# Group 6's attention behind group 7's gate, and another way to the last scores

## The edit

The transposes of group 6's softmax (`p2_turn`), its attention product (`attend`) and its result on VectorE leave the last step and go into `back`: the transposes behind the first product of group 7's gate, the copy of them ahead of the gate's exponential on ScalarE, the attention in two halves behind `outp_part(g, 3, 1)`, and the result in two halves of two samples on VectorE, one ahead of `mix1(g, 0)` and one ahead of `max2(g, one(3))`. The half of samples 2 and 3 goes to another PSUM bank (`attend_bank`).

For group 7, GpSimd adds x2 and the stage's embedding once (`q_last`), and the first product of the scores takes that sum in place of the embedding. `mix1` then begins from share0 in place of x2, so that x3_last holds all three shares; the scores' product with share0 is gone. In the rows of x3 (`rows_of_x2`, `rows_of_mix`) the first product takes x2 in place of share0 and stands earlier. The sums of the exponentials of samples 2 and 3 are accumulated by ScalarE, as those of 0 and 1 were, and `sum_last` on VectorE is gone. In the order of `back`, `outp_part(g, 1, 1)` goes ahead of `outp_part(g, FC - 1, 0)`. In the last step group 5's transposes go behind the next hidden chunk and its result goes ahead of `hidden_low` of chunk 9.

```diff
...
+        def attend_bank(g, b):
+
+            return acc_of(fixed(NG - 1), EX - 1) if before_last(g) and b >= GS // 2 else back_bank(g, b)
+
         def side_slot(g):
...
-            return (kb, acc_of(g, EX - 2), acc_of(g, EX - 1), fb)[b]
+            return (kb, acc_of(g, EX - 2), kb, fb)[b]
...
             def back(g):
-                pass
+
+                pool.wait_ge(x2_sb, GS * (g.n + 1))
+                pool.wait_ge(ld_emb[side_slot(g)], 16 * GS * (side_turn(g) + 1))
+                nc.gpsimd.tensor_tensor(q_last[:], x2t[g.p][:], emb_in[side_slot(g)][:], ALU.add).then_inc(qlast_sb, 1)
...
                 nc.scalar.copy(x3n[:, b, :], rows_bank(g, b)[:, b, :]).then_inc(x3n_sb, 1)
-
-            def exp_last(g, b):
-
-                act.wait_ge(nmax2_sb, GS * g.n + b + 1)
-                nc.scalar.activation(p2[:, b, :], back_bank(g, b)[:, b, :], ACT.Exp,
-                                     bias=nmax2[:, b:b + 1]).then_inc(p2_sb, 1)
...
                                 exp2(g)
-                            if c == 10:
+                            if c == 10 and not last(gm):
                                 copy_p2t(g)
...
             def back(g):
+                copy_p2t(fixed(g.n - 1))
                 gate((g,))
...
                 copy_rows(g, 0)
-                exp_last(g, 2)
+                exp2(g, one(2))
                 copy_p2t(g, one(1))
-                exp_last(g, 3)
+                exp2(g, one(3))
                 copy_rows(g, 1)
...
-            def result(g):
-                dve.wait_ge(pv_ps, GS * (g.n + 1))
-                nc.vector.tensor_tensor(out_sb[:, bass.ds(g.n * GS, GS), :], back_bank(g, 0)[:], x3t[g.p][:],
-                                        ALU.add).then_inc(out_rdy, GS)
+            def result(g, samples=ALL):
+                dve.wait_ge(pv_ps, GS * g.n + samples.stop)
+                nc.vector.tensor_tensor(out_sb[:, bass.ds(g.n * GS + samples.start, count(samples)), :],
+                                        attend_bank(g, samples.start)[:, samples, :], x3t[g.p][:, samples, :],
+                                        ALU.add).then_inc(out_rdy, count(samples))
...
+                dve.wait_ge(share0_sb, b + 1)
                 nc.vector.scalar_tensor_tensor(out=x3_last[:, b, :], in0=eo[:, g.p, 1, b, :], scalar=weight(g, b, 1),
-                                               in1=x2t[g.p][:, b, :], op0=ALU.mult, op1=ALU.add).then_inc(mix1_sb, 1)
+                                               in1=share0[:, b, :], op0=ALU.mult, op1=ALU.add).then_inc(mix1_sb, 1)
...
-            def sum_last(g, b):
-                dve.wait_ge(p2_sb, GS * g.n + b + 1)
-                nc.vector.tensor_reduce(sum2[:, b:b + 1], p2[:, b, :], AX, ALU.add).then_inc(sum_sb, 1)
-                dve.wait_ge(sum_sb, b - 1)
-
-            def rec_last(g, b):
-                dve.wait_ge(p2_sb, GS * g.n + b + 1)
-                nc.vector.reciprocal(rec2[:, b:b + 1], sum2[:, b:b + 1]).then_inc(rec2_sb, 1)
+            def rec_last(g, samples):
+                dve.wait_ge(p2_sb, GS * g.n + samples.stop)
+                nc.vector.reciprocal(rec2[:, samples], sum2[:, samples]).then_inc(rec2_sb, count(samples))
...
                 for c in range(CH):
+                    if c == 9 and last(gm):
+                        result(backs[0])
                     if c >= FC:
...
                         norm2(backs[-1])
-                    if c == 9 and last(gm):
-                        result(backs[0])
                     if c == 10 and gf is not None:
...
                         stacked_v()
-                if backs:
+                if backs and not last(gm):
                     result(backs[-1])
...
             def back(g):
+                early, late_half = HALVES
                 gate1((g,))
...
                 gate3((g,))
+
+                result(fixed(g.n - 1), early)
                 mix1(g, 0)
...
                 mix2(g, 0)
+                mix1(g, 2)
                 mix2(g, 1)
-                mix1(g, 2)
                 max2(g, one(0))
                 mix2(g, 2)
+                mix1(g, 3)
                 max2(g, one(1))
-                mix1(g, 3)
                 mix2(g, 3)
-                rec_last(g, 0)
                 max2(g, one(2))
-                rec_last(g, 1)
+                rec_last(g, early)
+                result(fixed(g.n - 1), late_half)
                 max2(g, one(3))
                 result_last(g, 0)
-                sum_last(g, 2)
-                rec_last(g, 2)
                 result_last(g, 1)
-                sum_last(g, 3)
-                rec_last(g, 3)
+                rec_last(g, one(2))
                 result_last(g, 2)
+                rec_last(g, one(3))
                 result_last(g, 3)
...
                 for b in range(samples.start, samples.stop):
-                    m = nc.tensor.matmul(back_bank(g, b)[:, b, :], side_in[side_slot(g)][:, b, :], p2t[:, b, :],
+                    m = nc.tensor.matmul(attend_bank(g, b)[:, b, :], side_in[side_slot(g)][:, b, :], p2t[:, b, :],
                                          start=True, stop=True)
...
                     if early is not None:
+                        if c == 8:
+                            p2_turn(early)
                         if c == 5:
...
                             scores2(g)
-                        if c == 11:
+                        if c == 11 and not last(gm):
                             attend(g)
...
                         outp(gm, c - LAG)
-                    if early is not None and c == 7:
-                        p2_turn(early)
                     if g is not None:
-                        if c == 10:
+                        if c == 10 and not last(gm):
                             p2_turn(g)
...
             def back(g):
+                early, late_half = HALVES
                 for k in range(FC - 1):
...
                 outp_part(g, 0, 1)
+                outp_part(g, 1, 1)
                 outp_part(g, FC - 1, 0)
-                outp_part(g, 1, 1)
                 gate1((g,))
+
+                p2_turn(fixed(g.n - 1))
                 outp_part(g, 2, 1)
...
                 outp_part(g, 3, 1)
+                attend(fixed(g.n - 1), early)
+                pe.wait_ge(early_sb, 1)
+                attend(fixed(g.n - 1), late_half)
                 pe.wait_ge(ld_kt[side_slot(g)], 16 * (side_turn(g) + 1))
-                pe.wait_ge(ld_emb[side_slot(g)], 16 * GS * (side_turn(g) + 1))
+                pe.wait_ge(qlast_sb, 1)
                 for b in range(GS):
-                    nc.tensor.matmul(back_bank(g, b)[:, b, :], emb_in[side_slot(g)][:, b, :], kt[side_slot(g)][:, b, :],
+                    nc.tensor.matmul(back_bank(g, b)[:, b, :], q_last[:, b, :], kt[side_slot(g)][:, b, :],
                                      start=True, stop=False)
...
                 def scores_of_mix(b):
-                    pe.wait_ge(share0_sb, b + 1)
-                    nc.tensor.matmul(back_bank(g, b)[:, b, :], share0[:, b, :], kt[side_slot(g)][:, b, :],
-                                     start=False, stop=False)
                     pe.wait_ge(mix2_sb, b + 1)
...
+                def rows_of_x2(b):
+
+
+                    pe.wait_ge(*((out_rdy, GS * g.n + GS // 2), (gsh_sb, gated((g,))[0] + 1), (x3n_sb, 1),
+                                 (eo_sb, EX * (g.n + 1)))[b])
+                    nc.tensor.matmul(rows_bank(g, b)[:, b, :], x2t[g.p][:, b, :], ident[:], start=True, stop=False)
+
                 def rows_of_mix(b):
-                    if b == 0:
-
-                        pe.wait_ge(out_rdy, GS * (g.n + 1))
-                    nc.tensor.matmul(rows_bank(g, b)[:, b, :], share0[:, b, :], ident[:], start=True, stop=False)
+                    pe.wait_ge(mix2_sb, b + 1)
                     nc.tensor.matmul(rows_bank(g, b)[:, b, :], x3_last[:, b, :], ident[:],
...
+                rows_of_x2(0)
+                rows_of_x2(1)
                 scores_of_mix(0)
+                rows_of_x2(3)
+                rows_of_mix(0)
                 scores_of_mix(1)
-                rows_of_mix(0)
+                rows_of_mix(1)
+                turn_last(0)
                 scores_of_mix(2)
-                turn_last(0)
-                rows_of_mix(1)
                 turn_last(1)
+                attend_last(0)
                 scores_of_mix(3)
-                attend_last(0)
+                rows_of_x2(2)
                 rows_of_mix(2)
+                attend_last(1)
                 turn_last(2)
-                attend_last(1)
-                turn_last(3)
                 rows_of_mix(3)
                 attend_last(2)
+                turn_last(3)
                 attend_last(3)
...
```

More of the change, by code:

```diff
@@ L154, in build @@
         x3_last = sb("x3_last", [128, GS, S])
+        q_last = sb("q_last", [128, GS, S])
         x3n = sb("x3n", [128, GS, D])
@@ L178, in build @@
         kept_sb = sem("kept_sb")
+        qlast_sb = sem("qlast_sb")
         ld_subj = sem("ld_subj")
```

(4 more changed lines are left out.)

## The program it belongs to

```python
x = x + _L0(x)                       # masked, position-weighted pooling
x = x + W[subject] @ x + b[subject]  # -> x2
# experts: eo by the selected weights, s0 and s1 by shared weights
eo, s0, s1 = (relu(x @ wi_e) @ wo_e for the three)
gate_in = concatenate([eo[:, 0], s0[:, 0], s1[:, 0]])
w = softmax(relu(gate_in @ g1) @ g2)
x = x + eo * w[0] + s0 * w[1] + s1 * w[2]     # -> x3
# attention; key and value are both the side input
q = x + embed[stage]
x = x + softmax(q @ side.T) @ side
```

## Baseline

| what | value |
| --- | --- |
| measured time, median of 3 | 215.78 us (215.59 to 216.99) |
| the profiled execution's own time | 217.07 us |
| span of its trace | 214.0 us |
| TensorE (PE) matmuls busy | 208.5 us, 97% |
| VectorE (DVE) busy | 145.7 us, 68% |
| ScalarE (ACT) busy | 126.2 us, 59% |
| share of PE in the chain that ended last | 92% |
| granted TensorE clock | 1.0 of full speed |
| group 6's result on DVE (L859), 128x512 | 0.69 us |
| gate weights of group 7 (gw, L824) end | at 205.45 us |
| last DVE result (L888, two samples) ends | at 211.79 us |

### One profiled run, no edit

How to read it: one execution, slowest core, us unless ns; L and a number is a source line. 1 busy time by engine, 2 the same in 40 slices (tenths; PEclk the granted TensorE clock), 3 DMA queues, 4 the chain that set the end, 5 groups by cost and what they waited for, 6 DMA issues and landing times.

```text
span 214.0 us, 4935 instructions
## 1 busy us (share of the span) xinstructions
PE 208.5 (97%) x1351; PEld 183.4 (86%) x1351; DVE 145.7 (68%) x471; ACT 126.2 (59%) x323; POOL 51.9 (24%) x84
## 2 busy tenths in 40 slices
PE   6999999999999999999999999999999999999995
PEld 2788888998899889988899889998899889987884
DVE  3867865384388857686288867686388867985574
ACT  3455646764667655874567755775467753556353
POOL 2040005500426015240415005240425106620000
PEclk9999999999999999999999999999999999999999
DMA  5999695538071206970199605970197505800201
GB/s 172 331 405 407 237 317 210 81 89 304 13 242 19 34 0 196 355 190 2 54 302 338 41 0 183 363 189 0 50 278 272 44 5 80 263 0 5 98 0 49
DMA packets 17941, 33.27 MB, mean 155 GB/s; under 512 B 2746, under 2 KB 3522, under 8 KB 17922
## 3 DMA queue, kind: packets, MB, share of 16 engines
q1 hardware_dynamic: 15984, 29.11, 38.7%
q0 software_dynamic: 1920, 3.94, 12.1%
q10 hardware_dynamic: 18, 0.00, 0.0%
HBM read 30.94 MB, written 2.10 MB: 154 GB/s over the span
## 4 chain that ended last, share of the span: by engine, by line
PE 92%; ACT 2%; DVE 1%; issue 1%; DMA 1%; DVEq 0%; ACTq 0%
PE hb L1087 14%; PE ab L1137 13%; PE hb L1124 7%; PE hb L1123 7%; PE hb L1122 7%; PE ab L1144 6%; PE ab L1145 6%; PE ab L1146 6%; PE fb L1081 3%; PE kb L1211 3%; PE fb L1061 2%; PE kb L1198 2%; ACT p L552 1%; PE fb L1053 1%; PE kb L1204 1%
## 5 line engine op out<-in xcount | busy, mean ns | idle before, releaser
L793 DVE SCALAR_TENSOR_TENSOR h_lo<-hb,h_hi 128x512 fp32r<-128x512 f32 x64 | 43.1, 687 | 19.5 <-ACT h_hi L504 19.5
L504 ACT ACTIVATE h_hi<-hb 128x512 fp32r<-128x512 f32 x64 | 37.5, 597 | 28.7 <-PE hb L1124 28.0
L1137 PEld LDWEIGHTS ab<-h_sel,wo_in 128*128 128x128 f32 x256 | 32.9, 191 | 2.3 <-ACT h_sel L504 0.2
L1137 PE MATMUL ab<-h_sel,wo_in 128*128 128x128 f32 x256 | 33.8, 275 | 0.0
L1087 PE MATMUL hb<-x2t,wi_in 128*128 128x128 f32 x256 | 32.1, 278 | 0.0
L1087 PEld LDWEIGHTS hb<-x2t,wi_in 128*128 128x128 f32 x256 | 30.6, 192 | 1.1 <-issue 0.5
L423 POOL TENSOR_TENSOR x2l<-x2t,x2h 128x512 fp32r<-128x512 f32 x7 | 9.0, 1287 | 83.7 <-ACT x2h L492 83.7
L1122 PE MATMUL hb<-x2h,swi_h 128*128 128x512 f32 x64 | 28.5, 445 | 0.0
L1144 PE MATMUL ab<-h_hi,swo_h 128*128 128x512 f32 x60 | 25.5, 426 | 0.0
L1124 PE MATMUL hb<-x2h,swi_l 128*128 128x512 f32 x64 | 25.3, 396 | 0.0
L1123 PE MATMUL hb<-x2l,swi_h 128*128 128x512 f32 x64 | 25.3, 396 | 0.0
(11 more groups left out here) (213 smaller groups left out, 364.2 us busy)
## 6 DMA issues: line engine op xcount, KB each, us to landing
wi_in<-in_wi SPq DMA_DIRECT2D x32, 256.0 KB, 4.0
wo_in<-in_wo SPq DMA_DIRECT2D x32, 256.0 KB, 5.1
x_in<-in_x SPq DMA_DIRECT2D x8, 256.0 KB, 5.5
kt<-in_sidet SPq DMA_DIRECT2D x8, 256.0 KB, 5.3
side_in<-in_side SPq DMA_DIRECT2D x8, 256.0 KB, 5.5
emb_in<-in_embed POOLq DMA_DIRECT2D x32, 64.0 KB, 3.6
xt_in<-in_xt SPq DMA_DIRECT2D x7, 256.0 KB, 5.4
wsub<-in_subj_wt POOLq DMA_DIRECT2D x28, 64.0 KB, 3.2
```

Source lines behind the costliest of these rows:

```text
L504: nc.scalar.activation(dst, flat(hb[c % NH]), ACT.Relu).then_inc(h_sb, 1)
L793: nc.vector.scalar_tensor_tensor(out=h_lo[c % NH][:], in0=flat(hb[c % NH]), scalar=0.0, in1=h_hi[c % NH][:].bitcast(F32), op0=ALU.max, op1 ...
L1137: m = nc.tensor.matmul(acc[:, b, :], wo_in[g.p][:, b, k, :], h_sel[c % NH][:, b, :], start=k == 0 and b == 0, stop=k == FC - 1, skip_group ...
```

## A guess before measuring

TensorE was taken as the limit until group 7's gate, then a chain through all three engines. The lead of about 1.5 us at the gate weights shrinks to 1.2 to 1.3; 215.78 - 1.3 = 214.5 us, range 213.4 to 215.8.

## Measured

New time over old: 0.9953, so close to no change.

| | before | after |
| --- | --- | --- |
| measured time, median | 215.79 us | 214.68 us |
| ratio, 95% interval | | 0.9953 (0.9935 to 0.9972) |
| span of the profiled execution | 214.0 us | 212.8 us |
| TensorE matmuls busy | 208.5 us | 207.1 us |

The kernel is 0.5% faster, 1.1 us. The spans of one kernel differ between executions (213.1 to 214.4 us for the kernel before), partly ahead of anything that the change touches: hidden chunk 7 of the last step, the last chunk ahead of all of it, starts between 189.26 and 189.76 us in the six traces of this document.

The account below looks back on a forecast made before the run.

Parts of the forecast that it names:

- the move that the forecast named: Group 6's transposes and attention leave the stretch ahead of group 7's gate: 1.59 us, about 1.8 us with the short stop.
- the lead at the gate weights: At the end of group 7's gate: weights expected about 1.5 us earlier, near 203.95 instead of 205.45.
- The 0.4 us that it charged for the transposes between the gate's two products: On TensorE in group 7's gate: group 6's transposes between its two products give back about 0.4 us.
- The lead of the gate: Ahead of group 7's gate: about 1.8 us goes away, so gate1 starts near 201.0 instead of 202.79.
- The loss behind the gate: Behind group 7's gate: maximum of sample 3 only 1.2 to 1.3 us earlier, then up to 0.3 us lost to ScalarE's sums.
- the same chain of about 2.4 us behind it to the last result: From the maximum of sample 3, expected near 208.1, to the last result: unchanged length, about 2.4 us.
- TensorE's fewer passes: Behind the gate: no share0 products of the scores, x2 products partly in a wait; over 1 us less on TensorE.
- the scores of sample 3 stand behind the attention of sample 0: In TensorE's tail: that attention hangs on ScalarE's exponentials and copies; no separate size given.
- VectorE's extra work: Behind the gate: two halves of group 6's result add 0.8 us, against 0.56 us of sums that went.
- the half result ahead of mix1: On VectorE: about 0.4 us, hiding that mix1 follows share0 by about 0.35 us.
- The second half: On VectorE ahead of the fourth maximum: the other half of group 6's result, in 0.8 us for both.
- The sum on ScalarE: Behind the maximum of sample 3: ScalarE's sums lose up to 0.3 us before the last result.

## Review

### Why the prediction was right in its sum and wrong in two of its terms

**The sum.** The forecast was 214.5 us, under 1% faster; 214.68 us was measured, 0.9953 of the time before (0.9935 to 0.9972). The sign holds by the move that the forecast named. That the size holds too is luck: the lead at the gate weights was 0.7 us larger than forecast and the loss behind them about 1 us larger, and the two errors largely cancel.

**The main cause.** The kernel is faster because group 6's transposes and attention left a stretch where TensorE was full and stopped for VectorE and ScalarE, and now run where group 7's gate leaves TensorE time. With group 6 alone put back into the last step, and all else of the change kept, the gate starts 2.2 us later, the last result ends 1.9 us later, and the kernel takes 217.13 us, longer than the 215.83 us of the kernel before. The forecast saw the gain in this move and was right in kind. The 0.4 us that it charged for the transposes between the gate's two products measured 0.33.

**The lead of the gate was sized too small.** The forecast counted about 1.8 us ahead of the gate and 1.5 us at the gate weights; measured from the last chunk that both kernels share, it is 2.59 and 2.19 us. One part is what group 6's transposes and attention took, 2.0 us instead of 1.8: from the last product ahead of the transposes to the first of hidden chunk 11 it took 1.11 us before and 0.24 after, from the last of hidden chunk 11 to the halves of the third expert 1.39 and 0.23. The other part the forecast left out: group 5's transposes behind a hidden chunk, in place of right behind the normalisation that they need, spare TensorE 0.41 us, and its result ahead of chunk 9's low part keeps VectorE from being late for chunk 10. The last 0.15 us lie in hidden chunk 11 and the third expert, which no longer begin behind a stop. With group 5's order alone put back the last result came 0.68 us later in the trace and the median span was 0.4 us longer; the whole kernel took 215.79 us, no less than the kernel before.

**The loss behind the gate was sized far too small.** The forecast let the tail lose 0.2 to 0.3 us of the lead up to the maximum of sample 3 and up to 0.3 behind it, and its sum took none of the latter. The tail loses 1.27 us, 0.55 from the gate weights to that maximum and 0.72 behind it. The failed step is "the same chain of about 2.4 us behind it to the last result": that chain is 3.12 us long. The new order on TensorE puts the transpose of sample 3 behind the attention of sample 2. The exponential of sample 3 had ended at 208.38 us, the transpose began at 209.14, because that attention waited for a copy on ScalarE, which in turn stood behind that same exponential and a copy of rows. With the transpose alone put first, the last result came 0.47 us earlier and the kernel took 214.03 us. The rest of the loss, 2.66 us of chain against 2.39 with the old scores, fits the reciprocal of sample 3 between the last two results, which was not tried. The Trainium skill says, in "PSUM — Partial Sum Buffer", section "Engine vs sequencer instructions", that matmuls start and complete in program order and that the queues of ScalarE and VectorE are strictly first in, first out. The trace agrees for TensorE, where that transpose stood 0.76 us behind a product that was not ready, and for ScalarE, where the copy of the rows of sample 1, whose product had ended near 205.9 us, started at 208.28 behind the exponential of sample 3.

**TensorE's fewer passes were taken for a gain that the end does not show.** The forecast counted over 1 us less of TensorE in a stretch where it was full. The new way of group 7's scores spares 8 passes (1343 matmul instructions instead of 1351). With the old scores put back and group 6 still moved, the last result came 0.89 us earlier than in the changed kernel, and from the gate weights to the maximum of sample 3 it took 4.34 us, against 4.49 with fewer passes. With the old scores the chain that ended last stays on TensorE from 204.59 to 209.33 us of that trace. With fewer passes TensorE stops for the other engines, and each sample's chain through VectorE, ScalarE and TensorE sets the time: the scores of sample 3 stand behind the attention of sample 0, and that behind a transpose that waits for ScalarE, as the forecast had said without a price of its own. The measured times show little of the 0.89 us, 214.50 against 214.68; the median spans, 212.0 against 212.9, show all of it. The difference lies outside the span, and no trace shows what it is.

**VectorE's extra work was judged right only in its first half.** The forecast said that the half result ahead of mix1 hides mix1's new wait for share0. With the half results away, mix1 still began 0.56 us behind the gate weights and VectorE was idle for 0.55 us there, so the half result costs nothing beside this wait. The second half was expected to cost 0.4 us as well, and is free too: without it, the maximum of sample 3 waited 0.74 us for TensorE in place of 0.39, and came 4.54 us behind the gate weights, with it 4.49. Beside the old scores, where mix1 does not wait for share0, the two halves go with a loss of 0.40 us from the gate weights to that maximum (4.34 against 3.94 us before). The first half accounts for it, as mix1 then starts 0.44 us behind the gate weights in place of 0.03; behind the second VectorE still stands idle for 0.40 us.

**The ledger at the last result.** Moving group 6 brings 1.94 us, group 5's order 0.68, the new scores take 0.89. These are the effects of undoing each alone; they add up to 1.73 us against the 0.92 measured, since they share waits. The new scores cost less beside group 6's half results, which fill the waits that they make: from the gate weights to the last result 0.88 us (7.61 against 6.73), and 1.31 (7.65 against 6.34) without the half results. And the changes ahead of the gate, of which group 5's order is the main one, are worth less where group 6 stays in the step: there gate1 came 0.36 us earlier than before, while with group 6 moved it came 0.72 us earlier for group 5's order alone. These two, 0.43 and 0.36 us, are nearly all of the 0.81 that is missing.

### What to carry to other kernels

Work of one stage that stands in a full engine's way is worth moving to where the next stage's small serial steps leave that engine time, even if a few tenths come back between those steps. Behind that point a shorter engine time is no gain if it is bought with a dependence between engines or a worse order: count each item's chain from its last input to its result, and look on an in-order engine for an instruction whose input has long been there but whose predecessor still waits. Free slots on one engine can be the other side of a wait made on another; measure work that fills them together with that wait.

### What the runs showed of the hardware

One thing was not expected. ScalarE's exponential with an accumulated sum shows as two rows, 0.37 and 0.19 us, that overlap: the chain of waits has 0.46 to 0.47 us for the pair, against 0.37 us for the exponential alone with the old scores. The sum on ScalarE thus put about 0.1 us into the last sample's chain, where the forecast allowed up to 0.3.
